# Another order of the same instructions on every engine of an eight-core transformer kernel

**Profiler page.** How to read it: one execution, slowest core, us unless ns; L and a number is a source line. 1 busy time by engine, 2 the same in 40 slices (tenths; PEclk the granted TensorE clock), 3 DMA queues, 4 the chain that set the end, 5 groups by cost and what they waited for, 6 DMA issues and landing times.

```text
span 212.9 us, 3434 instructions; the slowest of 8 cores (207.5 to 212.9 us)
## 1 busy us (share of the span) xinstructions
PE 198.2 (93%) x1166; PEld 146.1 (69%) x1166; DVE 153.7 (72%) x437; ACT 102.3 (48%) x220; POOL 36.0 (17%) x38
## 2 busy tenths in 40 slices
PE   7999999999999879968999799998989999989984
PEld 2675787897787457744988697963457998844453
DVE  2395677759687576526489889959996898478990
ACT  5797353753944039511543964443339114346333
POOL 1546115003304425000321120001001100010000
PEclk9999999999999999995899999999999999999999
DMA  5999300049100000391000065000000000000001
GB/s 131 238 307 317 106 0 0 7 90 207 73 5 0 0 0 6 73 220 76 3 2 2 0 183 193 0 2 0 3 0 0 0 3 0 0 0 6 0 0 49
DMA packets 5416, 12.25 MB, mean 58 GB/s; under 512 B 588, under 2 KB 2583, under 8 KB 5399
## 3 DMA queue, kind: packets, MB, share of 16 engines
q1 hardware_dynamic: 5255, 11.93, 20.4%
q10 hardware_dynamic: 144, 0.11, 0.3%
HBM read 11.72 MB, written 0.31 MB: 57 GB/s over the span
## 4 chain that ended last, share of the span: by engine, by line
PE 64%; DVE 14%; ACT 8%; DMA 5%; issue 5%; POOL 3%; DVEq 0%; ACTq 0%
PE bank L632 11%; PE bank L79 7%; PE bank L1450 7%; PE bank L80 6%; PE bank L81 6%; PE bank L1612 5%; DMA moe_weights<-spread_weights 4%; PE bank L1329 3%; DMA spread_weights<-moe_comb_turned 2%; PE bank L573 2%; PE bank L872 2%; POOL ret_y_rstd L909 1%; PE bank L561 1%; PE bank L1303 1%; PE bank L846 1%
## 5 line engine op out<-in xcount | busy, mean ns | idle before, releaser
L581 ACT ACTIVATE moe_gelu<-bank,small 128x256 f32<-128x256 f32 x68 | 31.5, 475 | 31.8 <-PE bank L81 31.3
L79 PE MATMUL bank<-moe_xh,fc1h 128*128 128x256 f32 x126 | 40.1, 318 | 0.3 <-POOL fc1l L245 0.3
L632 PE MATMUL bank<-moe_act,fc 128*128 128x256 f32 x136 | 36.0, 390 | 2.5 <-DVE moe_act L607 2.2
L594 DVE SCALAR_TENSOR_TENSOR moe_gated<-bank,small,moe_gelu 128x256 f32<-128x256 f32 x60 | 28.3, 480 | 13.0 <-ACT moe_gelu L581 12.8
L1612 PE MATMUL bank<-ones 128*128 128x512 bf16 x134 | 35.5, 406 | 1.1 <-DVE moe_chosen L416 1.1
L80 PE MATMUL bank<-moe_xh,fc1l 128*128 128x256 f32 x126 | 36.1, 286 | 0.0
L81 PE MATMUL bank<-moe_xl,fc1h 128*128 128x256 f32 x126 | 36.0, 286 | 0.0
L632 PEld LDWEIGHTS bank<-moe_act,fc 128*128 128x128 f32 x136 | 23.3, 189 | 8.4 <-DVE moe_act L607 4.6
L79 PEld LDWEIGHTS bank<-moe_xh,fc1h 128*128 128x128 f32 x126 | 24.4, 193 | 4.4 <-issue 2.5
L607 DVE SCALAR_TENSOR_TENSOR moe_act<-moe_weights,small,moe_gated 128x256 f32<-128x256 f32 x45 | 21.1, 501 | 6.3 <-DMA moe_weights<-spread_weights 4.4
L80 PEld LDWEIGHTS bank<-moe_xh,fc1l 128*128 128x128 f32 x126 | 24.5, 195 | 0.3
(11 more groups left out here) (232 smaller groups left out, 314.2 us busy)
## 6 DMA issues: line engine op xcount, KB each, us to landing
moe_weights<-spread_weights SPq DMA_DIRECT2D x9, 640.0 KB, 8.5
load_fc<-in_fc1T SPq DMA_DIRECT2D x3, 384.0 KB, 9.0
fc<-in_fc2T SPq DMA_DIRECT2D x3, 256.0 KB, 7.6
load_fc<-in_fc1T SPq DMA_DIRECT2D x2, 256.0 KB, 4.7
load_fc<-in_fc1T SPq DMA_DIRECT2D x1, 512.0 KB, 8.5
ret_rope<-in_rope SPq DMA_DIRECT2D x1, 512.0 KB, 9.7
ret_attn_w<-in_attnW SPq DMA_DIRECT2D x1, 384.0 KB, 10.2
fp4w_gate_up<-in_wgu SPq DMA_DIRECT2D x1, 384.0 KB, 9.4
```

The costliest lines, as they stand in the source:

```text
L79: pe.matmul(out, w_hi, x_hi, start=start, stop=False)
L581: act.activation(self.GS[:, g % self.GATES, :], self.gx_banks[g % 3][:, 0:CN], ACT.Gelu, bias=self.env.b1[:, i, 1:2]).then_inc(self.gelu_d ...
L594: dve.scalar_tensor_tensor(out, self.gx_banks[g % 3][:, CN:], self.env.b1[:, i, 0:1], self.GS[:, g % self.GATES, :], ALU.add, ALU.mult).th ...
L632: pe.matmul(y, env.fc2[:, i * P:(i + 1) * P], self.A[:, g % self.ACTS, :], start=(i == 0), stop=(i == SLOTS - 1)).then_inc(self.y_step, 1)
```

**Starting point.**

| | before |
|---|---|
| time, median of 3 runs | 214.47 us |
| the runs | 213.16, 214.47, 230.93 us |
| the profiled execution's own time | 214.67 us |
| span of its slowest core, spans of all | 212.9 us, 207.5 to 212.9 us |
| TensorE busy | 198.2 us (93%) |
| TensorE weight loads | 146.1 us (69%) |
| VectorE busy | 153.7 us (72%) |
| ScalarE busy | 102.3 us (48%) |
| GpSimd busy | 36.0 us (17%) |
| unread products | 134, 35.5 us |

**Task.**

```python
x = x + 0.5 * moe(layernorm(x))        # 15 experts, top 3, and 2 shared ones
x = x + retention(layernorm(x))        # 8 heads, decay, group norm, gate
x = x + 0.5 * moe(layernorm(x))        # the same experts again
x = x + 0.5 * fp4_ffn(layernorm(x))    # 4-bit blocks of 16, 128 -> 352 -> 128
x = x + diff_attention(layernorm(x))   # 16 sub-heads of 8 channels
x = x + 0.5 * fp4_ffn(layernorm(x))

# moe, with 17 slots (2 shared, 15 routed):
h = einsum('td,efd->etf', xt, fc1_w) + fc1_b
a = gelu(h[..., F:]) * h[..., :F] * geglu_mult
y = einsum('etd,te->td', einsum('etf,edf->etd', a, fc2_w) + fc2_b, comb)  # + shared
```

**Patch.** The same helper functions are called in another order on TensorE, ScalarE, VectorE and GpSimd; no work that is read is added or removed. The groups of unread products are placed and sized anew: 141 in all for 134. Those that write bank 7, at the beginning, are 27, 3, 9 and 1 for 15, 2, 2, 11 and 5; the groups of eleven and of five are gone from their places. In the rest there are 101 for 99. The DMA queue's program is untouched. The core of the diff:

```diff
     def pe_program(self, pe):
         moe.pe_turn_x(pe, 0)
-        self.pe_keep(pe, 7, 2)
+        self.pe_keep(pe, 7, 3)
         moe.pe_gate_up(pe, 0, 0)
+        moe.pe_logits(pe, 0)
         moe.pe_gate_up(pe, 0, 1)
-        moe.pe_logits(pe, 0)
+        self.pe_keep(pe, 7, 9)
+        moe.pe_down(pe, 0, 0)
         moe.pe_gate_up(pe, 0, 2)
-        self.pe_keep(pe, 7, 2)
-        moe.pe_down(pe, 0, 0)
         moe.pe_gate_up(pe, 0, 3)
         moe.pe_gate_up(pe, 0, 4)
+        moe.pe_turn_comb(pe, 0)
         moe.pe_down(pe, 0, 1)
+        self.pe_keep(pe, 7, 1)
+        moe.pe_weights(pe, 0)
         moe.pe_gate_up(pe, 0, 5)
-        self.pe_keep(pe, 7, 11)
-        moe.pe_turn_comb(pe, 0)
+        moe.pe_down(pe, 0, 2)
         moe.pe_gate_up(pe, 0, 6)
-        self.pe_keep(pe, 7, 5)
+        moe.pe_weights(pe, 2)
         moe.pe_turn_x(pe, 1)
-        moe.pe_weights(pe, 0)
-        moe.pe_down(pe, 0, 2)
-        moe.pe_down(pe, 0, 3)
         moe.pe_gate_up(pe, 0, 7)
         moe.pe_gate_up(pe, 0, 8)
-        load.pe_centre(pe, 0)
-        moe.pe_weights(pe, 2)
         moe.pe_gate_up(pe, 0, 9)
-        moe.pe_gate_up(pe, 0, 10)
+        moe.pe_down(pe, 0, 3)
+        moe.pe_logits(pe, 1)
         moe.pe_weights(pe, 4)
-        moe.pe_gate_up(pe, 0, 11)
-        moe.pe_gate_up(pe, 0, 12)
...
         moe.pe_gate_up(pe, 1, 13)
         moe.pe_gate_up(pe, 1, 14)
-        moe.pe_gate_up(pe, 1, 15)
+        moe.pe_down(pe, 1, 6)
         ret.pe_value(pe, 0, 0)
         ret.pe_value(pe, 0, 1)
-        moe.pe_gate_up(pe, 1, 16)
-        moe.pe_down(pe, 1, 6)
+        self.pe_keep(pe, 4, 5)
         ret.pe_pick(pe, 0)
         moe.pe_down(pe, 1, 7)
+        moe.pe_gate_up(pe, 1, 15)
         moe.pe_down(pe, 1, 8)
+        moe.pe_gate_up(pe, 1, 16)
         moe.pe_down(pe, 1, 9)
         moe.pe_down(pe, 1, 10)
         moe.pe_down(pe, 1, 11)
-        self.pe_keep(pe, 4, 8)
+        self.pe_keep(pe, 4, 1)
         moe.pe_down(pe, 1, 12)
         self.pe_keep(pe, 4, 3)
         ret.pe_turn_z(pe, 0)
+        self.pe_keep(pe, 4, 3)
+        ret.pe_out(pe, 0)
         moe.pe_down(pe, 1, 13)
-        ret.pe_out(pe, 0)
         moe.pe_down(pe, 1, 14)
         moe.pe_down(pe, 1, 15)
         moe.pe_down(pe, 1, 16)
-        self.pe_keep(pe, 4, 4)
+        self.pe_keep(pe, 4, 3)
         moe.pe_turn_y(pe, 1)
...
         ret.pe_values(pe, 1)
         ret.pe_project(pe, 1, 0)
         ret.pe_project(pe, 1, 1)
-        moe.pe_turn_comb(pe, 2)
         moe.pe_gate_up(pe, 2, 0)
         moe.pe_gate_up(pe, 2, 1)
+        moe.pe_gate_up(pe, 2, 2)
+        moe.pe_turn_comb(pe, 2)
         ret.pe_state(pe, 1)
         ret.pe_turn_qk(pe, 1)
-        moe.pe_gate_up(pe, 2, 2)
-        moe.pe_down(pe, 2, 0)
-        ret.pe_score(pe, 1, 0)
-        moe.pe_down(pe, 2, 1)
         moe.pe_gate_up(pe, 2, 3)
         moe.pe_gate_up(pe, 2, 4)
+        moe.pe_gate_up(pe, 2, 5)
+        ret.pe_score(pe, 1, 0)
+        moe.pe_gate_up(pe, 2, 6)
+        moe.pe_gate_up(pe, 2, 7)
+        moe.pe_down(pe, 2, 0)
+        moe.pe_down(pe, 2, 1)
         ret.pe_score(pe, 1, 1)
-        moe.pe_gate_up(pe, 2, 5)
-        moe.pe_gate_up(pe, 2, 6)
         moe.pe_down(pe, 2, 2)
+        moe.pe_gate_up(pe, 2, 8)
+        moe.pe_gate_up(pe, 2, 9)
         ret.pe_value(pe, 1, 0)
         ret.pe_value(pe, 1, 1)
-        moe.pe_gate_up(pe, 2, 7)
-        moe.pe_gate_up(pe, 2, 8)
+        moe.pe_down(pe, 2, 3)
+        moe.pe_down(pe, 2, 4)
         ret.pe_pick(pe, 1)
...
         moe.pe_down(pe, 3, 16)
+        self.pe_keep(pe, 4, 3)
+        moe.pe_turn_y(pe, 3)
+        fp4.pe_turn_x(pe, 0)
+        self.pe_keep(pe, 4, 3)
         fp4.pe_gate(pe, 0, 0)
-        fp4.pe_old(pe, 0)
-        moe.pe_turn_y(pe, 3)
         fp4.pe_up(pe, 0, 0)
-        self.pe_keep(pe, 4, 2)
+        self.pe_keep(pe, 4, 7)
         fp4.pe_gate(pe, 0, 1)
         fp4.pe_up(pe, 0, 1)
-        self.pe_keep(pe, 4, 10)
+        self.pe_keep(pe, 4, 2)
         fp4.pe_turn_x(pe, 1)
-        self.pe_keep(pe, 4, 2)
+        fp4.pe_old(pe, 0)
         fp4.pe_gate(pe, 1, 0)
         fp4.pe_up(pe, 1, 0)
         fp4.pe_gate(pe, 1, 1)
+        self.pe_keep(pe, 4, 2)
         fp4.pe_up(pe, 1, 1)
-        fp4.pe_old(pe, 1)
-        self.pe_keep(pe, 4, 17)
+        self.pe_keep(pe, 4, 18)
         fp4.pe_turn_h(pe, 0, 0)
         fp4.pe_turn_h(pe, 0, 1)
+        fp4.pe_old(pe, 1)
         fp4.pe_down(pe, 0, 0)
...
     def act_program(self, act):
-        load.act_sel(act, 1)
-        load.act_sel(act, 2)
+        moe.act_xt(act, 0)
         load.act_fc1_hi(act, 0)
-        moe.act_xt(act, 0)
         moe.act_x_hi(act, 0)
         load.act_fc1_hi(act, 1)
+        load.act_sel(act, 1)
         moe.act_gelu(act, 0, 0)
         moe.act_gelu(act, 0, 1)
+        moe.act_exp(act, 0)
+        load.act_fc1_hi(act, 2)
         moe.act_gelu(act, 0, 2)
-        load.act_fc1_hi(act, 2)
-        moe.act_exp(act, 0)
         moe.act_gelu(act, 0, 3)
+        moe.act_comb(act, 0)
         load.act_fc1_hi(act, 3)
         moe.act_gelu(act, 0, 4)
         moe.act_gelu(act, 0, 5)
-        moe.act_comb(act, 0)
         moe.act_gelu(act, 0, 6)
-        load.act_fc1_hi(act, 4)
+        moe.act_x_hi(act, 1)
         moe.act_xt(act, 1)
-        moe.act_x_hi(act, 1)
         moe.act_gelu(act, 0, 7)
         moe.act_gelu(act, 0, 8)
...
         ret.act_zt(act, 0)
         moe.act_y(act, 1)
+        moe.act_xt(act, 2)
         moe.act_x_hi(act, 2)
-        moe.act_xt(act, 2)
         ret.act_xt(act, 1)
+        ret.act_values(act, 1)
         moe.act_exp(act, 2)
         ret.act_gate(act, 1)
-        ret.act_values(act, 1)
+        moe.act_gelu(act, 2, 0)
+        moe.act_gelu(act, 2, 1)
         moe.act_comb(act, 2)
-        moe.act_gelu(act, 2, 0)
+        moe.act_gelu(act, 2, 2)
         ret.act_key(act, 1)
         ret.act_query(act, 1)
-        moe.act_gelu(act, 2, 1)
-        moe.act_gelu(act, 2, 2)
         moe.act_gelu(act, 2, 3)
         moe.act_gelu(act, 2, 4)
+        fp4w.act_down_square(act)
         moe.act_gelu(act, 2, 5)
         moe.act_gelu(act, 2, 6)
...
@@ -2018,12 +2022,12 @@
         moe.act_gelu(act, 3, 14)
         moe.act_gelu(act, 3, 15)
         moe.act_gelu(act, 3, 16)
+        moe.act_y(act, 3)
         fp4.act_xt(act, 0)
-        moe.act_y(act, 3)
+        fp4.act_centre(act, 1)
         fp4.act_silu(act, 0, 0)
-        fp4.act_centre(act, 1)
+        fp4.act_x_square(act, 1)
         fp4.act_silu(act, 0, 1)
...
     def dve_program(self, dve):
-        moe.ln.dve_stats(dve, 0)
         moe.ln.dve_scale(dve, 0)
-        moe.dve_x_lo(dve, 0)
+        moe.dve_logits(dve, 0)
         load.dve_fc2_scale(dve)
         moe.dve_gate(dve, 0, 0)
-        moe.dve_logits(dve, 0)
         moe.dve_mark(dve, 0)
+        moe.dve_x_lo(dve, 0)
         moe.dve_gate(dve, 0, 1)
-        moe.dve_gate(dve, 0, 2)
         moe.ln.dve_stats(dve, 1)
         moe.dve_choose(dve, 0)
         moe.dve_parts(dve)
+        moe.dve_gate(dve, 0, 2)
+        moe.dve_gate(dve, 0, 3)
         moe.ln.dve_scale(dve, 1)
-        moe.dve_gate(dve, 0, 3)
+        moe.dve_weigh(dve, 0, 2)
+        moe.dve_weigh(dve, 0, 3)
         moe.dve_gate(dve, 0, 4)
         moe.dve_gate(dve, 0, 5)
         moe.dve_gate(dve, 0, 6)
-        moe.dve_weigh(dve, 0, 2)
-        moe.dve_weigh(dve, 0, 3)
-        moe.dve_x_lo(dve, 1)
+        load.dve_half_bias(dve)
+        moe.dve_weigh(dve, 0, 4)
         moe.dve_gate(dve, 0, 7)
...
-        moe.dve_weigh(dve, 1, 11)
         moe.dve_weigh(dve, 1, 12)
         ret.dve_gated(dve, 0)
         moe.dve_weigh(dve, 1, 13)
+        moe.dve_gate(dve, 1, 16)
         moe.dve_weigh(dve, 1, 14)
         moe.dve_weigh(dve, 1, 15)
-        moe.dve_gate(dve, 1, 16)
         moe.dve_weigh(dve, 1, 16)
         ret.dve_add(dve, 0)
         moe.ln.dve_stats(dve, 2)
         moe.ln.dve_scale(dve, 2)
         moe.dve_add(dve, 1)
         ret.ln.dve_stats(dve, 1)
+        moe.dve_logits(dve, 2)
+        ret.dve_rope(dve, 1, 0)
         moe.dve_x_lo(dve, 2)
-        moe.dve_logits(dve, 2)
         moe.dve_mark(dve, 2)
+        ret.dve_rope(dve, 1, 1)
         moe.dve_choose(dve, 2)
-        ret.dve_rope(dve, 1, 0)
-        ret.dve_rope(dve, 1, 1)
-        ret.dve_state(dve, 1)
         moe.dve_gate(dve, 2, 0)
         moe.dve_gate(dve, 2, 1)
         moe.dve_gate(dve, 2, 2)
+        moe.dve_gate(dve, 2, 3)
+        moe.dve_gate(dve, 2, 4)
         ret.dve_mask(dve, 1, 0)
         ret.dve_mask(dve, 1, 1)
-        moe.dve_gate(dve, 2, 3)
+        moe.dve_gate(dve, 2, 5)
+        moe.dve_gate(dve, 2, 6)
+        ret.dve_state(dve, 1)
         moe.dve_weigh(dve, 2, 2)
         ret.dve_mask(dve, 1, 2)
+        moe.dve_gate(dve, 2, 7)
         ret.dve_mask(dve, 1, 3)
+        moe.dve_gate(dve, 2, 8)
         moe.dve_weigh(dve, 2, 3)
-        moe.dve_gate(dve, 2, 4)
+        moe.dve_gate(dve, 2, 9)
         moe.dve_weigh(dve, 2, 4)
-        moe.dve_gate(dve, 2, 5)
-        moe.dve_gate(dve, 2, 6)
+        fp4w.dve_down_round(dve)
```

(189 more changed lines are left out.)

134 lines of the change are left out of this document (53 added, 81 removed).

**Effect.** Slower: a run takes 2.1% more time than it did.

| | before | after |
|---|---|---|
| time, median | 214.06 us (4 runs) | 218.22 us (4 runs) |
| ratio to before | | 1.0214, 95% interval 1.0157 to 1.0271 |
| the profiled execution's own time | 214.67 us | 218.19 us |
| span of the slowest core, spans of all | 212.9, 207.5 to 212.9 us | 216.4, 209.8 to 216.4 us |

What follows compares the result with a forecast made beforehand. TensorE's list was taken to bound the kernel, except where a chain through other engines starves it. 214.5 + 1.2 (beginning) - 3.0 (middle) - 0.8 (tail) = 211.9 us, range 208.0 to 216.3 us.

Steps and rivals of the forecast that it cites:

- The middle: From 90 to 100 us: moved gates and gate-and-up pairs fill TensorE's wait for sequence 2's routing weights, -3.0 us.
- The opening: Ahead of the first transposition: twelve more unread products delay it about 2.8 us; net five products more, +1.2 us.
- The tail: Experts to 4-bit stage: a shorter TensorE chain; with the retention and attention stages, -0.8 us.
- The strongest way to a slower kernel: Beginning's 2.8 us never made up, weights 1 us later keep the hole: 218.3 us; slower by over 2%: 0.11.

**Why the prediction was wrong.**

The prediction said 211.9 us, 1.2% faster, in a range up to 216.3 us; the kernel took 218.22 us, a ratio of 1.0214 (1.0157 to 1.0271).

The main cause, shown: the new order of sequence 2's routing. Its weights are written to DRAM 9.2 us after the end of the first expert stage, for 5.5 us before, so they land too late, and TensorE waits up to 2.7 us for them near 95 us, on six of eight cores for three; on three of the six the granted clock falls behind the wait (0.92 and 0.74 in the two stretches of 10 us from 90 us on, on the slowest core). Besides, TensorE waits 0.41 and 0.79 us for VectorE's steps of that routing, on all eight cores. With the routing of that sequence alone put back in its old order, the time fell to a ratio of 1.0043 (1.0005 to 1.0081). How much of that is the late weights and how much TensorE's short waits was not tested apart; by the traces some 1.3 us are not the wait near 95 us, since on cores without it the time from 78 us to the end of the second expert stage of sequence 2 was 42.3 us with the new routing order and 41.0 us with the old one. The second cause: the twelve further unread products ahead of the first transposition. With 15 for 27 alone the ratio was 1.0148; with both undone it was 0.9968 (0.9937 to 1.0000), below that of the routing alone. With both undone none of the loss is left.

Point by point:

- **The middle, counted as -3.0 us: the step that failed.** The prediction saw the right hole, TensorE's wait near 95 us with 2.6 us idle and 3.4 us of clock lost, and the right filling, gates and gate-and-up pairs moved ahead of the first weighing. It priced the later start of the weights at two gelus, about 1 us. It is 3.7 us. The prediction looked at the two gelus ahead of the copy and not at what stands with them: the gelu table load of 1.28 us now stands ahead of the copy too, and the retention's values, moved ahead of the exponentials, made ScalarE wait 1.45 us. On ScalarE's timeline these and the two gelus (0.84 us) are nearly all of the 3.7 us. VectorE's part of the routing came nearly as late: the turned weights were ready only 0.5 us ahead of the copy, so the load and the gelus alone bound it by 0.5 us. The waits of TensorE for VectorE's routing steps, 1.2 us, it put at nothing. Everything that was moved in to fill the hole was used up, since the hole moved along: on the slowest core idle time and lost clock came to 6.1 us for 6.0. From the end of the first expert stage (78 us) to the last down product of the experts the kernel needs 2.0 us more on the median of the cores (61.39 for 59.40 us), 1.5 us more on the slowest, in place of 3.0 us less. With the routing back in its old order it needed 58.98 us. So even then the filling had brought 0.4 us there and not 3 (1.0 us with the opening undone as well).
- **The opening, counted as +1.2 us: right sign, and its net size close.** Twelve products more were priced at 2.8 us ahead of the first transposition; it came 2.1 us later. At the end of the first expert stage of sequence 1, at 78 us, 1.7 us of that remained. The reason given in the way to a slower kernel, weight conversions of ScalarE that come later, is not borne out: with 15 for 27 products and all else as in the new order, that end lay at 77.66 us, for 77.93 before. That the net count is five products said less than where they stand: the twelve are in front of everything, while the eleven and the five that went had stood where the routing of sequence 0 was waited for, and TensorE now idles 1.6 us there. Yet with fifteen and without those groups the granted clock fell on two of eight cores (0.93 and 0.73 in the two stretches of 10 us from 10 us on, on the slowest); these two end the first expert stage of sequence 1 some 3 us later than the others. The prediction has no term for that.
- **The tail, counted as -0.8 us: missed too, by less.** From the last down product of the experts to the end it is 71.61 us for 71.46 (medians; no core is more than 0.03 us from its median), so nothing was won in the 4-bit and attention stages; the retention that the term also names lies in the stretch before, and is in its 2.0 us. The end of the kernel does lie 1.0 us nearer to the end of the second expert stage of sequence 2 (88.71 for 89.68 us), but only since the new order does 15 more products, an estimated 1.8 us, ahead of that point.
- **The strongest way to a slower kernel, 218.3 us, is nearly what happened**, by partly its own reasons: the opening not made up, and weights that leave late and keep the hole. That its figure fits is luck in part. Its terms were 2.8 and 1.0 us. On the slowest core of the profiled executions the loss is 1.91 us at 78 us, 1.45 us from there to the last down product of the experts and 0.16 us behind it, 3.5 us in all (216.4 for 212.9 us). It stood in the text as an exception, and no row was given that made it less likely than the sum. ScalarE's timeline between the two stages, read before predicting, would have shown the load.

The Trainium skill, in "ScalarE: Activation LUTs", section "What ACT_TABLE_LOAD costs", gives a table load 1283 ns, and every load here took 1.28 us. The page adds a drain of about 1380 ns to each switch; in the trace of before the exponentials start at 80.71 us, right behind a load from 79.42 to 80.70 us, and that load starts 0.02 us behind the activation before it (79.01 to 79.40 us), so no such drain shows and the measured 1.28 us decides.

**What to carry to other kernels.**

Moving independent work into a wait helps only as long as what is waited for still starts when it did: follow the chain back through the producing engine's own list, table loads included, even where that engine is busy for less than half of the time. A function of another table placed ahead of a small copy costs its own time and its load, and a call with an operand that isn't ready costs its wait. Unread products that keep the clock up belong where TensorE would wait anyway, as the eleven and the five did; ahead of the first real product only as many as fit before its operand is there. And a stage's length says what a new order did only when the same work lies between its two ends.

**What the runs showed of the hardware.**

- A VectorE step with two operands in on-chip memory ended only with the GpSimd product beside it: 1.25 us for 0.19 us, ending within 0.1 us of a product of 1.50 us; 1.75 us for a step of two numbers a partition beside a product of 1.80 us. With the GpSimd call moved away, the first was 0.19 us again. The Trainium skill, in "SBUF — State Buffer", section "SBUF: two separate sides", says that of such a VectorE instruction and a GpSimd instruction that reads this memory, the one that starts first gets a shared pair of ports for the whole instruction, and the other is blocked. These traces agree: both times GpSimd's product had started first (86.43 for 86.72 us, 16.65 for 16.72 us).
- The first fifteen unread products took 5.33 us on one core of a run and 6.37 us on another of an equal opening. And 27 took 8.50 us, 0.31 us each on average, for 0.42 us each of fifteen in 6.37 us. In that timeline the weight loads between them start 0.43 us apart until 6.19 us, and then fourteen of them take 2.91 us, 0.21 us each; for 512 columns these are the two clock levels, 1.2 and 2.4 GHz. The row of the first 10 us reports a granted clock of 1.00 all the same, so a slow opening does not show there.
- Of three transfers of 640 KB each issued together, the first landed after 4.2 to 7.3 us, depending on the core, in one and the same execution of after. So a wait for it hits some cores and spares others, and the slowest of eight sets the time. What decides which core is slow was not tested.
